# A first layer norm on GpSimd, and step sizes projected by channel, in an eight-core Mamba-2 layer

## The diff under test

- The norm is applied on GpSimd, `(x - mean) * rstd` in one operation with two scalars by partition, no longer on ScalarE as `x * rstd + shift`; the two operations that make `shift` go.
- The step sizes are projected with the weights as the stationary operand. A group makes four products of up to 384 columns, which put its result by channel into 16 rows of a bank that two groups share (rows 0 to 15 and 32 to 47; the rest of `wdt` is zero). ScalarE copies the bank to SBUF, TensorE turns it in up to 3 transposes, and ScalarE copies the 16 columns of each block out. Before, each block had four products with x as the stationary operand.
- The bias product of the second branch contracts over 128 rows instead of 64.
- The convolution of the first 8 groups uses three banks in turn (`zf_bank` joins), and the transposes of x for these use `yd_bank` alone.
- The order of the calls in the streams of GpSimd, VectorE, ScalarE and TensorE is another, in nearly every place.

The diff, with the lists of calls cut to the start of GpSimd's:

```diff
-        wdt = sb("wdt", [P, KD, 2 * H], F32R)
+        wdt = sb("wdt", [P, KD, LO + P], F32R)
...
-        fb2 = sb("fb2", [2 * LO, D], F32R)
-        ones_r = sb("ones_r", [2 * LO, P], F32R)
+        fb2 = sb("fb2", [P, D], F32R)
+        ones_r = sb("ones_r", [P, P], F32R)
...
+        dtc = ft[:, OB - 2:OB].rearrange("p b n -> p (b n)")[:, 0:W3]
         hh = sb("hh", [P, 2, D])
+        ones = hh[:, 0, 0:P]
...
         def conv_bank(k, ct):
+            if k < KF:
+                return (conv0, conv1, zf_bank)[conv_use(k, ct) % 3]
             return (conv0, conv1)[conv_use(k, ct) % 2]
 
         def xt_bank(k, kd):
 
-            return zf_bank if kd == 0 or k > KF else yd_bank
+            return yd_bank if k < GROUPS - 1 else zf_bank
...
             def constants():
+                g.memset(wdt[:, :, :].bitcast(F32), 0.0).then_inc(wdt_blank, 1)
...
-                g.tensor_tensor(shift1[:, 0:n], mv1[:, 0:n, 0], minus_one[:, 0:n], ALU.mult).then_inc(rs1_done, 1)
-
-            def norm_shift(k):
-                n = blocks_of(k)
-                pool.wait_ge(rs1_done, 2 * k + 2)
-                g.tensor_tensor(shift1[:, 0:n], shift1[:, 0:n], rs1[:, 0:n], ALU.mult).then_inc(shift1_done, 1)
+
+            def norm_apply(k):
+                pool.wait_ge(rs1_done, k + 1)
+                if k >= RING:
+                    pool.wait_ge(xt_in_psum, KD * (k - RING + 1))
+                for j in range(blocks_of(k)):
+                    last = g.tensor_scalar(xn[:, k % RING, j], xin[:, k % RING, j], mv1[:, j, 0:1], rs1[:, j:j + 1],
+                                           ALU.subtract, ALU.mult)
+                last.then_inc(xn_done, 1)
...
+            constants()
             decay_tables()
-            constants()
             norm_variance(0)
             norm_scale(0)
-            norm_shift(0)
+            norm_apply(0)
...
             def dt_split():
                 dve.wait_ge(l_part[0], 16)
                 cols = slice(WB + P, WB + P + H)
-                v.tensor_copy(wdt[:, :, 0:H], win[:, :, cols]).then_inc(r_dt, 1)
+                dve.wait_ge(wdt_blank, 1)
+                v.tensor_copy(wdt[:, :, LO:LO + H], win[:, :, cols]).then_inc(r_dt, 1)
                 dve.wait_ge(r_dt, 1)
-                v.tensor_tensor(wdt[:, :, H:2 * H], win[:, :, cols], wdt[:, :, 0:H].bitcast(F32), ALU.subtract).then_inc(r_dt, 1)
+                v.tensor_tensor(wdt[:, :, LO + H:LO + 2 * H], win[:, :, cols], wdt[:, :, LO:LO + H].bitcast(F32), ALU.subtract).then_inc(r_dt, 1)
...
-            def norm_apply(k):
-                act.wait_ge(shift1_done, k + 1)
-                if k >= RING:
-                    act.wait_ge(xt_in_psum, KD * (k - RING + 1))
-                for j in range(blocks_of(k)):
-                    last = s.activation(xn[:, k % RING, j], xin[:, k % RING, j], ACT.Identity, bias=shift1[:, j:j + 1],
-                                        scale=rs1[:, j:j + 1])
-                last.then_inc(xn_done, 1)
-
...
             def dt_out(q):
                 n = slots(q)
-                act.wait_ge(dt_in_psum, min(U * (q + 1), BB + OB))
+                act.wait_ge(dt_turned, q + 1)
                 if q >= 1:
                     act.wait_ge(soft, SOFT * (q - 1) + 1)
-                s.activation(dtv[:, 0:n].rearrange("p j c -> p (j c)"), small[:, 0:n * 2 * H], ACT.Copy).then_inc(dt_read, 1)
+                if n == U:
+                    to = dtv[:, :, :].rearrange("p (a j) c -> p a j c", a=2)
+                    fr = small[:, 0:W3].rearrange("p (j a c) -> p a j c", j=S, c=LO)[:, 0:2, :, 0:2 * H]
+                else:
+                    to = dtv[:, 0:n]
+                    fr = small[:, 0:n * P].rearrange("p (j c) -> p j c", c=P)[:, :, 0:2 * H]
+                s.activation(to, fr, ACT.Copy).then_inc(dt_read, 1)
+
+            def dt_copy(q):
+                w = min(slots(q), S) * P
+                act.wait_ge(dt_in_psum, min(2 * (q + 1), GROUPS))
+                if q >= 1:
+                    act.wait_ge(dt_turned, q)
+                s.activation(dtc[:, 0:w], small[:, 0:w], ACT.Copy).then_inc(dt_copied, 1)
...
-            def dt_project(k, j):
+            def dt_project(k):
+
                 pe.wait_ge(xl_done, KD * (k + 1))
                 if k == 0:
                     pe.wait_ge(r_dt, 2)
-                if j == 0 and k % 2 == 0:
-                    take(small, dt_read, unit(k) + 1)
-                xh, xl = ([xhl[:, k % RING, a, kd, LEAD + j * P:LEAD + (j + 1) * P] for kd in range(KD)] for a in (0, 1))
-                at = (slot(k) + j) * 2 * H
-                to = small[:, at:at + 2 * H]
-                mul(to, xh[0], wdt[:, 0], start=True, stop=False)
-                mul(to, xh[1], wdt[:, 1], start=False, stop=False)
-                mul(to[:, 0:H], xl[0], wdt[:, 0, 0:H], start=False, stop=False)
-                last = mul(to[:, 0:H], xl[1], wdt[:, 1, 0:H], start=False, stop=True)
+                if k % 2 == 0:
+                    take(small, dt_copied, unit(k) + 1)
+                w = blocks_of(k) * P
+                a = slot(k) // S
+                only = k % 2 == 0
+                for i, (half, kd) in enumerate(itertools.product((0, 1), range(KD))):
+                    last = mul(small[:, 0:w], wdt[:, kd, (1 - a) * LO:(1 - a) * LO + P], xhl[:, k % RING, half, kd, LEAD:LEAD + w],
+                               start=only and i == 0, stop=i == 2 * KD - 1 and (not only or k == GROUPS - 1))
                 last.then_inc(dt_in_psum, 1)
+
+            def dt_tokens(q):
+                pe.wait_ge(dt_copied, q + 1)
+                take(small, dt_read, q + 1)
+                for j in range(min(slots(q), S)):
+                    last = tr(small[:, tok(0, j)], dtc[:, tok(0, j)], ident[:, :])
+                last.then_inc(dt_turned, 1)
```

More of the change, by code:

```diff
@@ L735, in _ @@
             norm_variance(7)
+            norm_scale(7)
+            halo(4)
+            norm_apply(7)
+            weigh_front(1, 2)
             run_on(1, 3)
-            norm_scale(7)
+            z_low()
             run_on(1, 2)
+            dt_sum(2)
+            norm_variance(8)
             run_on(1, 1)
@@ L796, in _ @@
             series_join(3, 3)
+            series_join(3, 4)
+            halo(8)
+            dt_end(3)
+            halo(9)
+            decay_exponents(3)
+            weigh_front(4, 2)
             weigh_front(5, 0)
[L798 to L799 removed]
             valid_dt(3)
[L801 removed]
             combine(3)
@@ L804, in _ @@
             run_on(3, 4)
+            weigh_front(5, 1)
+            weigh_front(5, 2)
+            add_bias(8)
             run_on(3, 3)
@@ L837, in _ @@
             weigh_front(7, 2)
-            add_bias(9)
             spread_rows(8)
[L840 to L843, removed]
             skip_x(0)
             skip_x(1)
+            combine(4)
+            weigh_x(0)
+            decay_state(0)
+            weigh_x(1)
             add_skip(0)
-            weigh_x(1)
+            decay_state(1)
+            rms_scale(0)
             add_skip(1)
-            decay_state(1)
+            skip_x(2)
+            weigh_x(2)
+            add_bias(9)
             decay_state(2)
-            rms_scale(0)
             spread_rows(9)
+            add_skip(2)
+            skip_x(3)
+            dt_sum(5)
+            dt_biased(5)
             add_bias(10)
[L854 to L858, removed]
             dt_relu(5)
+            softplus_den(5)
+            weigh_x(3)
             rms_scale(1)
-            add_input(0)
-            last_variance(0)
-            softplus_den(5)
             decay_state(3)
[L865 to L869, removed]
+            rms_scale(2)
             series_start(5)
             series_square(5)
-            add_skip(3)
+            add_input(0)
             series_terms(5)
+            last_variance(0)
+            last_scale(0)
             series_join(5, 0)
@@ L876, in _ @@
             series_join(5, 2)
-            rms_scale(2)
+            add_skip(3)
+            series_join(5, 3)
+            last_variance(1)
+            series_join(5, 4)
             last_scale(1)
-            series_join(5, 3)
-            series_join(5, 4)
             dt_end(5)
-            valid_dt(5)
[L883 to L888, removed]
+            decay_state(4)
+            decay_exponents(5)
+            add_input(1)
+            add_input(2)
+            skip_x(4)
+            weigh_x(4)
+            valid_dt(5)
+            last_variance(2)
             add_skip(4)
+            last_scale(2)
             rms_scale(3)
             spread_rows(10)
+            skip_x(5)
             weigh_x(5)
-            last_variance(2)
-            last_scale(2)
+            rms_scale(4)
+            combine(5)
+            add_skip(5)
             decay_state(5)
[L896 to L899, removed]
+            add_input(3)
+            weigh_x(6)
             last_variance(3)
-            add_input(3)
-            last_scale(3)
-            weigh_x(6)
             skip_x(6)
```

(296 more changed lines are left out.)

799 lines of the change are left out of this document (350 added, 449 removed).

## The program it belongs to

```python
xn = layernorm(x)                                   # (x - mean) / sqrt(var + eps)
z, xBC, dt = split(xn @ W_in)                       # 512, 768, 8 columns
dt = softplus(dt + dt_bias)
xBC = silu(causal_conv(xBC, conv_w) + conv_b)       # 4 taps
xs, B, C = split(xBC)                               # 8 heads of 64, state of 128
y = ssd(xs * dt, dt * -exp(A_log), B, C) + xs * D
y = rms_norm(y * silu(z)) * rms_w
h = xn + y @ W_out
attn = layernorm(h) * ln_g + ln_b
ffn = tanh(xn @ weight @ aux_weight1 @ aux_weight2 + bias)
return x + attn + ffn
```

## Baseline

| | before |
|---|---|
| time, median of 3 runs | 231.77 us (231.4 to 232.38) |
| span of the profiled execution (slowest core) | 230.4 us (cores 228.6 to 230.4) |
| granted TensorE clock, mean of the two dies | 0.998 and 0.993 |
| TensorE busy | 210.8 us, 91%, 1250 products |
| VectorE busy | 188.6 us, 82% |
| ScalarE busy | 171.5 us, 74%; of it `xn` 16.9 us for 32 |
| GpSimd busy | 149.2 us, 65% |
| TensorE idle before the first transposes | 9.9 us, released by ScalarE `xn` |
| TensorE idle before convolution products | 2.0 us, released by VectorE `u` |

### Profiler output for the unedited kernel

The page is one execution under the profiler, slowest core; times in us unless marked ns, Lnnn a source line. Parts: engine busy times, 40 slices in busy tenths (PEclk is TensorE's granted clock), DMA queues, the critical chain, the costliest instruction groups (busy, mean ns, idle before and its releaser), DMA issues.

```text
span 230.4 us, 4283 instructions; the slowest of 8 cores (228.6 to 230.4 us)
## 1 busy us (share of the span) xinstructions
PE 210.8 (91%) x1250; PEld 173.7 (75%) x1250; DVE 188.6 (82%) x397; ACT 171.5 (74%) x314; POOL 149.2 (65%) x321
## 2 busy tenths in 40 slices
PE   0299889998999999999999999999999999999990
PEld 0159768877797888988799777778978898778780
DVE  1368999999999999797976677798767998978884
ACT  2556989999999998999958988596854867745320
POOL 7243778497194842687382598753686986999174
PEclk9999999999999998899999999999999999999999
DMA  5998422200201000000000000000000000000102
GB/s 112 239 290 203 81 71 70 68 3 0 62 6 48 3 1 3 0 0 0 3 0 1 0 4 0 0 3 1 0 0 3 24 0 26 0 24 3 47 0 68
DMA packets 8618, 8.45 MB, mean 37 GB/s; under 512 B 658, under 2 KB 8340, under 8 KB 8596
## 3 DMA queue, kind: packets, MB, share of 16 engines
q1 hardware_dynamic: 8452, 8.14, 13.1%
q10 hardware_dynamic: 144, 0.05, 0.1%
HBM read 7.14 MB, written 1.05 MB: 36 GB/s over the span
## 4 chain that ended last, share of the span: by engine, by line
PE 76%; DVE 7%; ACT 5%; issue 4%; DMA 3%; POOL 3%; SPq 1%; POOLq 0%; ACTq 0%; DVEq 0%
PE conv L1923 22%; PE zf_bank L1923 9%; PE st_bank L2014 8%; PE yd_bank L2092 6%; PE tok L1923 5%; PE tok L1997 4%; DVE u L982 4%; DMA xin<-in_x_dram 3%; PE st_bank L2099 3%; PE st_bank L2105 3%; PE yd_bank L2111 2%; PE tok L2083 2%; PE tok L2066 2%; PE tok L2082 2%; ACT u L1577 1%
## 5 line engine op out<-in xcount | busy, mean ns | idle before, releaser
L982 DVE SCALAR_TENSOR_TENSOR u<-conv,smalls,u 128x384 f32<-128x384 f32 (+1 forms) x174 | 102.5, 599 | 15.7 <-ACT u L1577 12.0
L1923 PE MATMUL conv<-xhl,wh 128*128 128x388 f32 (+1 forms) x232 | 64.9, 362 | 2.3 <-DVE u L982 2.0
L1923 PEld LDWEIGHTS conv<-xhl,wh 128*128 128x128 f32 x232 | 39.5, 190 | 9.1 <-issue 8.1
L1577 ACT ACTIVATE u<-conv,smalls 128x384 f32<-128x384 f32 (+1 forms) x58 | 38.2, 661 | 9.5 <-PE conv L1923 9.2
L1923 PE MATMUL conv<-xhl,wl 128*128 128x388 f32 (+1 forms) x116 | 39.0, 336 | 0.0
L557 POOL TENSOR_TENSOR xw<-xr,wts 128x512 f32<-128x512 f32 x24 | 25.0, 1044 | 8.4 <-ACT xr L1598 4.8
L1590 ACT ACTIVATE xs<-u 128x768 f32<-128x768 f32 (+3 forms) x36 | 24.8, 702 | 0.1
L2014 PE MATMUL st_bank<-xw,bt 128*128 128x512 f32 x48 | 24.0, 599 | 0.0
L1923 PEld LDWEIGHTS conv<-xhl,wl 128*128 128x128 f32 x116 | 22.1, 190 | 0.0
L1923 PE MATMUL zf_bank<-wh,xhl 128*128 128x512 f32 (+1 forms) x64 | 19.5, 356 | 0.0
L938 DVE BATCH_NORM_STATS2 st<-xin 128x6 f32<-128x256 f32 x32 | 11.6, 412 | 9.3 <-DMA xin<-in_x_dram 9.2
(11 more groups left out here) (193 smaller groups left out, 534.5 us busy)
## 6 DMA issues: line engine op xcount, KB each, us to landing
xin<-in_x_dram SPq DMA_DIRECT2D x9, 384.0 KB, 3.9
out_dram<-obuf SPq DMA_DIRECT2D x8, 128.0 KB, 1.7
lay<-in_w_in_dram SPq DMA_DIRECT2D x2, 256.0 KB, 4.9
lay<-in_w_in_dram SPq DMA_DIRECT2D x1, 512.0 KB, 8.2
mm<-in_w_out_dram SPq DMA_DIRECT2D x1, 512.0 KB, 5.4
xin<-in_x_dram SPq DMA_DIRECT2D x3, 128.0 KB, 2.1
lay<-in_f1t_dram SPq DMA_DIRECT2D x1, 256.0 KB, 7.2
lay<-in_f2t_dram SPq DMA_DIRECT2D x1, 256.0 KB, 7.9
```

The lines of the kernel that those rows point to most:

```text
L982: v.scalar_tensor_tensor(out=u[:, ct, 0:w], in0=conv_bank(k, ct)[:, at:at + w], scalar=cw[:, ct, t:t + 1], in1=u[:, ct, 0:w], op0=ALU.mult ...
L1577: s.activation(u[:, ct, 0:w], conv_bank(k, ct)[:, LEAD:LEAD + w], ACT.Identity, bias=cb[:, ct:ct + 1], scale=cw[:, ct, HALO:TAPS]).then_in ...
L1923: last = mul(to, a, c, start=i == 0, stop=i == len(pairs) - 1)
```

## On the chip

Run time went up by 7.9%.

The changed kernel takes 250.75 us (median of 4 runs, 249.81 to 251.32) where the kernel before took 231.59 us in the same session: a ratio of 1.0789 with a 95% interval of 1.0748 to 1.0829, so 19 us slower. The prediction was 225.0 us, with a range of 221.5 to 229.5 us.

The account below looks back on a forecast made before the run. TensorE was taken to set the pace from about 16 to 222 us, as far as VectorE and ScalarE can follow. The sum was 231.8 - 5 - 3 - 1 + 0.7 + 1.5 = 225 us, range 221.5 to 229.5 us.

Parts of the forecast that it names:

- 0 to 1 us: Early start: norm on GpSimd takes 2.1 to 3.2 us instead of 1.59, dropped shift operations return 0.4 to 0.6 us.
- room for 25 us more: GpSimd over the whole kernel: gains about 25 us of work, has 18.8 of 30 us busy at 40 to 70 us.
- The estimate: GpSimd's norm operation: 0.7 to 1.05 us, from 0.73 us for a 256-element operation of two tensors.
- strongest way to the other side: Early groups: GpSimd's norm over 1.2 us a block, holding up transposes and weighing 1 us a group, giving 234 us.
- a chance of 0.07 for slower: Whole kernel: chance 0.07 of slower by over 0.5%, against 0.87 faster by over 0.5% and 0.06 within 0.5%.
- the sum: Whole kernel: 231.8 - 5 - 3 - 1 + 0.7 + 1.5 = 225 us.
- The savings on TensorE: TensorE's stream: 5 us off from step-size products and 3 us from eight bias products at 128 rows.
- a wide step-size product: TensorE's step sizes: 44 products of up to 384 columns, 0.18 us each, 7.6 us, plus 1.9 us of transposes.
- the 0.12 us of the row: TensorE's old step sizes: 128 narrow products at 0.12 us of the chain each, about 14.5 us.
- 1 to 2 us aside for VectorE: Early part, VectorE at 29.0 of 30 us busy: perhaps 1 to 2 us of the early gain lost to it.
- third bank one of 1 us: Convolution: the third bank may return part of the 2 us TensorE waited for VectorE; 1 us in the sum.

## Review

### Why the prediction was wrong

**The main cause is the norm on GpSimd, and the prediction gave it 0 to 1 us.** Moved alone, in the order of before, it took the kernel from 232.2 to 255.6 us. In the changed kernel, the norm put back on ScalarE gave 10.3 of the 19 us back (250.75 to 240.46 us). The prediction reasoned that GpSimd, with 18.8 of 30 us busy at 40 to 70 us, had room for 25 us more. Room on average was there; room at the right place in an in-order stream was not. A group's three operations take 3.65 us in one piece, and whatever stands behind them waits. With the norm moved alone, TensorE waited 3.8 us for the softplus that the sums need (0.8 before) and 5.0 us in three waits for the weighed tokens (no such wait before). With the norm left on ScalarE and the same 32 operations made on GpSimd for nobody, the kernel took 260.3 us (232.5 us without them). So it is the room taken in GpSimd's order that costs, and not the longer making of x itself. That order also delays x: ScalarE's norm waits for a shift from GpSimd, and began 3.0 us later in group 2, the third (20.4 against 17.4 us). What each of the things that wait there costs was not separated.

**The operation was sized too small.** The estimate was 0.7 to 1.05 us a block, from a two-tensor operation of the same width (0.73 us). It takes 1.24 us, 39 us in all. GpSimd's busy time rose by 37 us, where the prediction had 25. The loop from one group's norm to the next (norm, sums, power) became 5.4 us; between ScalarE's norms of the same two groups it was 3.0 us. The Trainium skill, GPSIMD Engine Reference, section "Engine selection", calls elementwise work with one input roughly line-rate; this trace has the one-tensor operation with two scalars slower than the two-tensor one, and the measurement decides. The sentence on the strongest way to the other side named this mechanism and nearly this size (over 1.2 us a block, holding up transposes and weighing, 234 us). Its 1 us a group was too little (23.5 us over 11 groups with the norm moved alone), and its share in a chance of 0.07 for slower far too small.

**Missing from the sum: the clock.** With the norm alone moved, after a wait of 3.2 us TensorE worked through the following 5 us at a granted clock of 0.50, the 1.2 GHz level. It ran the same 1250 products and was busy 219.7 us instead of 210.8: 8.9 us of the 23.9 us of span are clock, 15.0 us are idle time. In the changed kernel the clock costs some 6 us more than before, by an estimate from its windows of 2 us (busy time times what the granted clock lacks of 1: 7.6 against 1.7 us). The Trainium skill, TensorE: Matmul & The Clock Gate, section "What's actually happening", says that the gate goes by how busy the engine has been lately; the trace agrees where its clock falls behind waits of 3 us. In the kernel before it also fell once with hardly a wait ahead of it: to 0.58 and 0.56 at 90 to 94 us, after TensorE had been busy 3.6 of 4 us, with 28 products, 16 of them step-size products of 8 or 16 columns.

**The savings on TensorE were sized right product by product and put on a path that did not let them through.** Forecast were 0.18 us for a wide step-size product and 0.4 us saved on each of eight bias products; measured were 0.18 us, and 0.83 us for seven products instead of 1.21. (The 128 narrow products at the 0.12 us of the row come to 15.4 us, not to the 14.5 us of the prediction; in the chain three of four take 0.11 us, which gives about 14.4.) Yet with these two parts alone, in the old order, the kernel took 234.35 us and not 224. TensorE was busy 5.3 us less, of 8 forecast, and idle 8.0 us more: it waited 6.7 us for VectorE's taps (2.0 before), and GpSimd waited 12.9 us for the step sizes (7.9 before), which now go through a copy, transposes and a second copy. Which of the two costs more stays open. The prediction set 1 to 2 us aside for VectorE and nothing for the longer way. That TensorE is busy 28.5 of 30 us was read as the path; VectorE at 29.0 and ScalarE at 28.9 of 30 us in the same window were as near to it, and VectorE's share of the chain that ended last rose from 7% to 16%.

**The start was forecast 0 to 1 us later; the first convolution product came 14.5 us later** (34.2 against 19.6 us). The reorder was not looked at: the split of the step-size weights stood behind the sums of group 3, and these behind the norm of group 2. The norm moved alone put the first product at 25.7 us, 6.1 us later, and the new order with the norm on ScalarE at 27.9 us, 8.3 us later, so the delay has both causes. Mending the order with the norm on GpSimd made the first product 7.8 us earlier and gave 7.0 us (243.75 us). With the norm on ScalarE the same edit moved it by only 1.0 us and gave nothing (241.2 against 240.5 us), so what the start costs there is not known.

**The new order as a whole** had no term in the sum, and its third bank one of 1 us. With the norm on GpSimd it is worth 6.5 us (257.3 against 250.75 us), with the norm on ScalarE it costs 6.1 us (234.35 against 240.46 us). What in it costs there, the late start, the rest of the order or the third bank, was not tried. The waits for VectorE's taps that the bank should shorten were 3.9 us in the changed kernel and 2.0 us before. Step by step from the kernel before, the step sizes and the bias cost about 2 us, the new order 6 and the norm 10; with the norm moved ahead of the order, it costs 23 and the order gives 6.5 back. Either way, the norm is the largest term.

### What to carry to other kernels

An engine that is 65% busy has no room if its stream is in order and short links of a chain stand in it: before work is moved there, ask which instruction will stand behind it and who waits for that one. One way to try a move is to add the work on the new engine without removing it from the old: if that alone costs the time, the cost lies in that engine's order. Look then in the trace whether the old work still is as early as before, since it may wait for the same engine. Where three engines are each over 95% busy in a window, what one of them saves is not yet saved time.

### What the runs showed of the hardware that was not expected

- On GpSimd one operation with two scalars by partition (subtract, multiply) on 128x256 f32 takes 1.22 to 1.25 us (means of 32 in each of five kernels), longer than a two-tensor add of the same width (0.73 us) and longer than a two-tensor product of twice the width (1.04 to 1.07 us).
- A 64-row product among 128-row ones costs TensorE about 0.4 us: seven products of a branch take 1.21 us with it and 0.83 us with all of them 128 rows deep.
- In the changed kernel a wait of 3.3 us was followed by 5 us at a granted clock of 0.51. With the norm alone moved, several such waits cost 8.9 us of TensorE's time for the same 1250 products.
- The clock also fell with hardly a wait: in the kernel before it was 0.58 and 0.56 at 90 to 94 us. In the 4 us ahead of that TensorE was busy 3.6 us, with 16 step-size products of 8 or 16 columns among others. With the step sizes by channel and the 128-row bias alone, the clock stayed at 1.00 there.
